# An LSTM step on five engines: one semaphore for the two results that each VectorE scan needs, and gate o ahead of gate f

**Profile.** The page is one execution under the profiler, slowest core; times in us unless marked ns, Lnnn a source line. Parts: engine busy times, 40 slices in busy tenths (PEclk is TensorE's granted clock), DMA queues, the critical chain, the costliest instruction groups (busy, mean ns, idle before and its releaser), DMA issues. The chain is left out here.

```text
span 785.4 us, 18919 instructions
## 1 busy us (share of the span) xinstructions
PE 557.4 (71%) x4711; PEld 429.3 (55%) x4712; DVE 474.4 (60%) x2391; ACT 390.8 (50%) x1620; POOL 182.3 (23%) x352
## 2 busy tenths in 40 slices
PE   4566666666666666666279889898989898860697
PEld 1255555555555555554156566666666666550596
DVE  3455555555555555554518777989898989943242
ACT  3345454554545545455344565656655565450354
POOL 3300000000000000000011544444553635435143
PEclk9655555555555555556685787868878897595699
DMA  4290000000000000000110110101010100001231
GB/s 141 74 297 0 0 0 0 0 0 0 0 0 0 0 0 0 0 0 0 52 58 8 48 34 23 54 2 55 1 55 2 55 1 1 1 1 66 70 91 47
DMA packets 14627, 24.27 MB, mean 31 GB/s; under 512 B 3392, under 2 KB 8640, under 8 KB 14448
## 3 DMA queue, kind: packets, MB, share of 16 engines
q1 hardware_dynamic: 13248, 20.96, 8.6%
q0 software_dynamic: 1184, 2.83, 1.0%
q10 hardware_dynamic: 144, 0.00, 0.0%
HBM read 18.45 MB, written 5.32 MB: 30 GB/s over the span
## 5 line engine op out<-in xcount | busy, mean ns | idle before, releaser
L494 PE MATMUL bank<-h,wh 128*128 128x8 f16 x2304 | 92.7, 171 | 115.6 <-DVE h L436 115.6
L494 PEld LDWEIGHTS bank<-h,wh 128*128 128x128 f16 x2304 | 76.3, 105 | 135.6 <-DVE h L436 135.6
L481 PE MATMUL bank<-xn_in,wi 128*128 (+1 forms) x392 | 120.3, 401 | 3.0 <-PEq L150 3.0
L450 ACT ACTIVATE sig_ig<-bank 128x16 f32<-128x16 f32 x192 | 35.5, 185 | 148.5 <-PE bank L494 148.5
L481 PEld LDWEIGHTS bank<-xn_in,wi 128*128 128x128 f32 x392 | 98.6, 311 | 4.6 <-issue 4.5
L425 DVE SCALAR_TENSOR_TENSOR cell<-sig_ig 128x8 f32<-128x8 f32 x192 | 32.4, 169 | 112.3 <-ACT sig_ig L450 112.3
L1158 DVE MATCH_REPLACE8 rest<-m,rest 128x192 f32<-128x192 f32 x288 | 95.6, 341 | 0.0
L1153 DVE MAX8 m<-rest 128x8 f32<-128x192 f32 x288 | 83.5, 344 | 0.0
L560 POOL MEMSET ones<- 8x128 f32 x1 | 0.2, 196 | 322.6 <-POOLq L368 322.6
L1210 POOL TENSOR_TENSOR prob<-keep,ex 128x192 f32<-128x192 f32 x96 | 55.6, 594 | 45.8 <-DVE keep L1170 41.4
L436 DVE TENSOR_TENSOR_SCAN h<-mul,add 128x40 f16<-128x40 f32 x192 | 46.4, 242 | 25.4
(11 more groups left out here) (228 smaller groups left out, 1091.3 us busy)
## 6 DMA issues: line engine op xcount, KB each, us to landing
ew<-expert SPq DMA_DIRECT2D x16, 258.0 KB, 2.6
xw<-expert SPq DMA_DIRECT2D x1, 4112.0 KB, 14.2
ew<-expert SPq DMA_DIRECT2D x16, 256.5 KB, 3.2
scr_x<-blank SPq DMA_DIRECT2D x1, 2441.5 KB, 20.7
xs<-scr_x SPq DMA_DIRECT2D x19, 128.5 KB, 2.1
tw<-tokw SPq DMA_DIRECT2D x1, 512.0 KB, 3.7
x_sb<-xT SPq DMA_DIRECT2D x1, 512.0 KB, 4.6
h_in<-txtT SPq DMA_DIRECT2D x1, 512.0 KB, 7.5
```

The source lines that it names most:

```text
L481: pe.matmul(o, wi[:, j * P:(j + 1) * P], xn_in[:, cols], start=(j != 2), stop=False, skip_group_check=True)
L494: mm = pe.matmul(gate_out(j, k, q * B, (q + 1) * B), wh[w][:, j * P:(j + 1) * P], h16[:, :, part], start=False, stop=False, skip_group_che ...
```

**Timings so far.**

| what | value |
|---|---|
| time, median of 3 | 786.45 us (785.56 to 789.42) |
| the profiled execution | 787.26 us, span 785.4 us |
| stretch 37 to 363 us (the LSTM): DVE busy | 167.79 us of 326.00 |
| the same stretch: ACT busy | 162.90 us |
| the same stretch: PE busy, granted clock | 208.86 us, 0.50 |

**Task.**

```python
def step(carry, xt):
    h, c = carry
    gates = xt + h @ W_hh.T
    i, f, g, o = jnp.split(gates, 4, axis=-1)
    i = jax.nn.sigmoid(i); f = jax.nn.sigmoid(f)
    g = jnp.tanh(g);       o = jax.nn.sigmoid(o)
    c = f * c + i * g
    h = o * jnp.tanh(c)
    return ((h, c), h)
```

**Patch.** The pair of results that a scan needs counts on one semaphore, and the scan waits for twice the step's number: i*g (DVE) and the sigmoid of f (ACT) for the first scan, the reciprocal (DVE) and the tanh (ACT) for the second. TensorE forms gate o ahead of gate f, and ScalarE activates o ahead of f. The operations and their shapes stay.

```diff
                             dve.wait_ge(s_sig, t + 1)
                             dve.scalar_tensor_tensor(cell[:, p, 2:2 * B + 2:2], sig_ig[:, 1, :], -0.5, sig_ig[:, 0, :],
-                                                     ALU.add, ALU.mult).then_inc(s_ig, 1)
-                            dve.wait_ge(s_sigf, t + 1)
-                            dve.wait_ge(s_ig, t + 1)
+                                                     ALU.add, ALU.mult).then_inc(s_igf, 1)
+                            dve.wait_ge(s_igf, 2 * t + 2)
                             dve.tensor_tensor_scan(cell[:, 1 - p, 0:2 * B], sig_f[:, :, :].rearrange("p b k -> p (b k)"),
                                                    cell[:, p, 1:2 * B + 1], 0.0, ALU.mult, ALU.add).then_inc(s_c, 1)
                             dve.wait_ge(s_neg, t + 1)
-                            dve.reciprocal(mul5[:, :, 3], o_neg[:, :]).then_inc(s_rec, 1)
-
-                            dve.wait_ge(s_rec, t + 1)
-                            dve.wait_ge(s_tanh, t + 1)
+                            dve.reciprocal(mul5[:, :, 3], o_neg[:, :]).then_inc(s_rectanh, 1)
+
+                            dve.wait_ge(s_rectanh, 2 * t + 2)
                             dve.tensor_tensor_scan(h16[:, :, :].rearrange("p b k -> p (b k)"),
...
-                            act.wait_ge(s_fps, t + 1)
-                            act.activation(sig_f[:, :, 1], f_ps[k][:, q * B:(q + 1) * B], ACT.Sigmoid,
-                                           scale=1.0 / WSC).then_inc(s_sigf, 1)
                             act.wait_ge(s_hq, t + 1)
                             act.wait_ge(s_o, t + 1)
                             act.activation(mul5[:, :, 1::3],
                                            o_ps[k][:, q * B:(q + 1) * B].unsqueeze(2).to_broadcast([P, B, 2]),
                                            ACT.Sigmoid, scale=1.0 / WSC).then_inc(s_sigo, 1)
+                            act.wait_ge(s_fps, t + 1)
+                            act.activation(sig_f[:, :, 1], f_ps[k][:, q * B:(q + 1) * B], ACT.Sigmoid,
+                                           scale=1.0 / WSC).then_inc(s_igf, 1)
...
                             act.activation(add5[:, :, 0::3],
                                            cell[:, 1 - p, 1:2 * B + 1:2].unsqueeze(2).to_broadcast([P, B, 2]),
-                                           ACT.Tanh, scale=2.0).then_inc(s_tanh, 1)
+                                           ACT.Tanh, scale=2.0).then_inc(s_rectanh, 1)
...
                             recur(2).then_inc(s_igps, 1)
+                            recur(3).then_inc(s_o, 1)
                             recur(1).then_inc(s_fps, 1)
-                            recur(3).then_inc(s_o, 1)
```

More of the change, by code:

```diff
@@ L354, in build @@
             ig_ps, f_ps, o_ps = [bank[0], bank[1]], [bank[2], bank[3]], [bank[4], bank[5]]
-            s_zero, s_h16, s_igps, s_fps, s_o, s_sig, s_sigf, s_sigo, s_neg, s_rec, s_ig, s_c, s_tanh, s_hq = (
-                sem(n) for n in ("s_zero", "s_h16", "s_igps", "s_fps", "s_o", "s_sig", "s_sigf", "s_sigo", "s_neg",
-                                 "s_rec", "s_ig", "s_c", "s_tanh", "s_hq"))
+            s_zero, s_h16, s_igps, s_fps, s_o, s_sig, s_sigo, s_neg, s_igf, s_c, s_rectanh, s_hq = (
+                sem(n) for n in ("s_zero", "s_h16", "s_igps", "s_fps", "s_o", "s_sig", "s_sigo", "s_neg",
+                                 "s_ig_and_f", "s_c", "s_reciprocal_and_tanh", "s_hq"))
             ITER = T // (2 * G)
```

**Estimate beforehand.** The prediction took a ring of waits to bound the LSTM stretch. One wait fewer per scan gave 0.10 us per step, 19 us; lowered to 0.09 us, 17 us in all, it forecast 769 us, range 759 to 785.

**Outcome.** New time over old: 0.9722, so faster.

The changed kernel takes 765.55 us (median; 761.91 to 767.84) against 787.93 us, a ratio of 0.9722 with a 95% interval of 0.9679 to 0.9765: 22.4 us less, or 0.117 us for each of the 192 steps. It is faster, and inside the range of the forecast. The profiled execution took 764.83 us, its span is 762.9 us.

What follows compares the result with a forecast made beforehand.

Steps and rivals of the forecast that it cites:

- The ring of waits as the bound: LSTM stretch: bounded by products, sigmoid of i and g, i*g, first scan, tanh, second scan, next products; no busy engine.
- 0.05 us less at each scan: Gaps before both scans: one wait in place of two gives about 0.05 us each, 0.10 us per step, 19 us.
- the allowance for a late f: First scan: f as late as i*g, no slack left; 0.09 us per step taken, 17 us in all.
- A scan takes longer because it has two waits: Before each scan: gap 0.10 us with two waits, against 0.04 us at links with a single wait.
- The new order of the gates as a risk for f: Before the first scan: sigmoid of f, now last gate, would end at 301.80 against 301.79 for i*g.
- a help because o comes sooner: Before the second scan: o and its negated copy come sooner, so the reciprocal should not hold it; no size given.
- The way to the other side: Scans: own start or register work fills the 0.10 us gap, late f adds 10 us, to 796 us; slower given 0.12.

**Why the prediction was right, and where its mechanism was too coarse.**

The forecast was 769 us, measured were 765.55. The main cause: before, each scan had two waits, and the result that held it stood on the wait written last. The trace shows that wait as an instruction of its own ahead of the scan, and the scan starts 0.10 us after that result. With one wait, which the scan itself carries, it starts 0.03 to 0.04 us after the last result. Two scans in each of 192 steps give 0.118 us a step, and the LSTM went from 323.7 to 301.3 us, which is all of the 22.4 us.

- The ring of waits as the bound: right. No instruction of the ring got shorter by more than 0.005 us; only the two gaps before the scans moved, and the time followed them.
- 0.05 us less at each scan: right for the first (0.101 to 0.051 us), too small for the second (0.101 to 0.033 us). That is the mis-sized term of the sum. The forecast took 0.05 us for the gap after one wait, where its own rows had 0.04; the second scan needs 0.033 after the tanh. With the allowance for a late f its sum came to 0.09 us a step and 17 us; measured were 0.117 and 22.4.
- A scan takes longer because it has two waits: right only for the order in which they were written. With the two waits of the kernel before merely written in the other order, the first scan started 0.033 us after i*g, still with two waits. With gate o ahead and the second scan's waits turned round, on separate semaphores, its gap was 0.033 us too and the kernel took 776.48 us (0.9856 of the kernel before), against 788.43 (0.9999) with the old order of the waits. And one wait added to the changed kernel's second scan, met long before, brought the gap back from 0.033 to 0.103 us and the time from 765.55 to 778.93. What costs 0.06 to 0.07 us is a late result on the wait written last of two. The trace of the kernel before already held a sign of it: in 24 of its 192 steps the reciprocal, on the wait written first, ended after the tanh, and the scan started only 0.04 to 0.06 us after it.
- The new order of the gates as a risk for f, and as a help because o comes sooner: both sides came true. f started 0.22 us after the start of the sigmoid of i and g, as taken, and it ended last in nearly every step, by about 0.01 us in most and by about 0.05 in one of eight. What the prediction named but did not price is that the order is needed: with the semaphores alone, in the old order, the reciprocal ended after the tanh and held the second scan, and the LSTM took 305.8 us instead of 301.3. The order alone gave nothing (ratio 0.9999).
- The way to the other side, that the gap of 0.10 us is the scan's own start or that register work for the doubled count fills it: neither. The gaps closed with that register work in place; the trace of the changed kernel shows it as one register operation of 53 ns a step on VectorE's sequencer (DVEq), which starts about with i*g (first ones both at 36.9 us) and is over before the 169 ns of i*g are:

```profile
L427 DVEq FUSED_REGOPS  x192: 53/53/53, 36.9 to 338.3; - x192
```

That the price comes from where the wait stands is shown by the runs, and the trace shows the instruction in which it is paid. In the kernel before, L428 and L435 are the lines of the waits written last, for i*g and for the tanh.

```profile
L428 DVEq EVENT_SEMAPHORE  x192: 21/21/21, 37.4 to 361.1; - x192
L435 DVEq EVENT_SEMAPHORE  x192: 21/21/21, 37.9 to 361.7; - x192
```

In the changed kernel with the met wait put ahead, L434 is the line of the second scan's other wait, for the reciprocal and the tanh:

```profile
L434 DVEq EVENT_SEMAPHORE  x192: 21/21/21, 38.1 to 351.2; - x192
```

Of two waits the one written last is a separate instruction of 21 ns, once a step, and the one written first is carried by the scan; with the waits in the other order the two semaphores change places in the trace. The changed kernel has no such instruction at its scans. In one step of the kernel before, read to the nanosecond, i*g ends at 301.791 us, the separate wait runs from 301.829 to 301.850, and the scan starts at 301.894: 0.038, 0.021 and 0.044 us. All 1728 scans with two waits, in the five kernels that have them, start within 0.004 us of the later of two times: 0.101 us after the result of the wait written last, and 0.034 us after that of the wait written first. That covers the gate order put in alone, too: f, on the wait written first, then ends last, mostly by about 0.01 us, so i*g on the wait written last still sets the start.

What fills the 0.044 us between the separate wait and the scan is not shown. The Trainium skill, "Advanced Engine Details and Errata", section "Sequencer Loop", says that the sequencer pushes an engine instruction into a queue and that the instruction then waits for its semaphore; that would explain the short gap of a wait which the scan itself carries. The two gaps of 0.033 and 0.101 us agree with it, but no run here shows the queue itself.

**What to carry to other kernels.**

In a ring of short instructions, look at the gap between the last result and the instruction that needs it: an instruction with two waits paid 0.06 to 0.07 us here when the late result was on the wait written last, so count both results on one semaphore, or write the late one's wait first. Then read again which result is late: a shorter gap at one link can turn the pair at the next one round, as the reciprocal and the tanh did. An edit that is worth nothing alone (the gate order) may be needed for another one's full gain, so measure both alone and together.

**What the runs showed of the hardware that was not expected.**

- A wait that was met long before is not free: beside the wait that ends the idle time and written ahead of it, it cost 0.07 us a step (gap 0.033 to 0.103 us), because the late wait then became the separate instruction. A met wait written last cost nothing to speak of: with the two waits of the kernel before turned round, the first scan started 0.033 us after i*g.
- ScalarE may show the same: behind the sigmoid of i and g, f with one wait started 0.08 us after that sigmoid's start, o with two waits 0.14 us after it, and f then 0.08 to 0.09 us after o. The trace has o's wait for its product as a separate instruction of 17 ns on ScalarE, 192 times. As f ends last before the first scan in the changed kernel, o's second wait is the next one to try; no run took it away.
